# Both score pairs of an attention step ahead of all its maxima pairs on TensorE

## The edit

TensorE's program issues the score pairs of a step one after the other and then the step's maxima pairs. Before, a step with two score pairs went score, maxima, score, maxima. The programs of the engines that read the banks are as they were; the bank of each pair is picked anew, since the picking follows the order of issue.

```diff
                 for e in range(NSTEP):
                     maxes = list(max_pairs_of_step(e)) if n1 else []
                     pairs = len(step_pairs(e))
-                    score_pair(n, g, e, 0, where)
-                    for m in maxes[0:1] if pairs == 2 else maxes:
+                    for i in range(pairs):
+                        score_pair(n, g, e, i, where)
+                    for m in maxes:
                         max_pair(n + 1, g1, m, where)
-                    if pairs == 2:
-                        score_pair(n, g, e, 1, where)
-                        for m in maxes[1:]:
-                            max_pair(n + 1, g1, m, where)
                     if e % PV_EVERY == PV_EVERY - 1:
                         for back in range(LAG + PV_EVERY - 1, LAG - 1, -1):
```

## The program it belongs to

```python
q = _layernorm((x @ Wq.T).reshape(N, L, H, D).transpose(0, 2, 1, 3), gq, bq)
k = _layernorm((x @ Wk.T).reshape(N, L, H, D).transpose(0, 2, 1, 3), gk, bk)
v = (x @ Wv.T).reshape(N, L, H, D).transpose(0, 2, 1, 3)
scores = jnp.where(causal, jnp.einsum('nhld,nhmd->nhlm', q, k), NEG)
out = jnp.einsum('nhlm,nhmd->nhld', softmax(scores), v)
x = x + out.transpose(0, 2, 1, 3).reshape(N, L, EMB) @ Wo.T + bo
# then, on the normalised x, for each expert e of 8:
h = relu(hs @ wi.T + bi + (hs @ lora_A[e].T) @ lora_B[e].T)
out = out + gate[e] * (h @ wo.T + bo)
```

## The kernel as it stood

| | |
|---|---|
| median of three runs | 983.48 us (983.08 to 989.13) |
| profiled execution, its own time | 979.75 us |
| its span | 977.9 us |
| TensorE matmuls busy | 868.1 us (89%) |
| VectorE busy | 672.8 us (69%) |
| ScalarE busy | 562.8 us (58%) |
| GpSimd busy | 380.6 us (39%) |
| 300 to 400 us: TensorE, VectorE, ScalarE busy | 90.58, 77.05, 69.24 us |
| maxima reductions (line 1149), 60 to 640 us | 629, 364.3 us, 113.7 us idle before them |
| exponentials (line 788), 60 to 640 us | 638, 305.8 us, 107.8 us idle before them |

### Its profile

How to read it: one execution, slowest core, us unless ns; L and a number is a source line. 1 busy time by engine, 2 the same in 40 slices (tenths; PEclk the granted TensorE clock), 3 DMA queues, 4 the chain that set the end, 5 groups by cost and what they waited for, 6 DMA issues and landing times. The chain is left out here.

```text
span 977.9 us, 19109 instructions
## 1 busy us (share of the span) xinstructions
PE 868.1 (89%) x6880; PEld 607.9 (62%) x6880; DVE 672.8 (69%) x1366; ACT 562.8 (58%) x1209; POOL 380.6 (39%) x428
## 2 busy tenths in 40 slices
PE   1689889988888998898998998899999999999996
PEld 1655555545545555555555543468888888888885
DVE  7577877677987677978767788556646566465542
ACT  2305667677577667677667757765544454444453
POOL 6114234345235235335335531344443443434332
PEclk9866999999999999999999999999999999999999
DMA  2281524645634655543554464120101011010000
GB/s 75 71 189 45 143 72 126 143 118 137 156 92 102 156 127 145 134 115 97 141 148 132 116 153 161 44 67 25 44 1 45 1 44 44 1 44 1 22 22 22
DMA packets 49772, 86.07 MB, mean 88 GB/s; under 512 B 10640, under 2 KB 12048, under 8 KB 49552
## 3 DMA queue, kind: packets, MB, share of 16 engines
q1 hardware_dynamic: 49680, 84.85, 32.7%
HBM read 46.29 MB, written 38.01 MB: 86 GB/s over the span
## 5 line engine op out<-in xcount | busy, mean ns | idle before, releaser
L1149 DVE TENSOR_REDUCE maxima<-ring 128x1 f32<-128x512 f32 (+3 forms) x640 | 369.8, 630 | 123.7 <-PE ring L529 87.6
L788 ACT ACTIVATE prob<-ring 128x512 f32<-128x512 f32 (+2 forms) x640 | 306.4, 563 | 107.8 <-PE ring L559 107.0
L945 POOL TENSOR_SCALAR_AFFINE_SELECT prob<-prob 128x512 f32<-128x512 f32 x128 | 82.2, 643 | 282.7 <-ACT prob L788 282.6
L519 PE MATMUL ring<-f_k_t,f_q_t 48*128 48x512 f32 (+3 forms) x768 | 145.4, 398 | 45.4 <-ACT prob L788 26.0
L1638 POOL TENSOR_TENSOR h<-h 128x512 f32<-128x512 f32 x64 | 90.1, 1408 | 187.3 <-ACT h L1563 187.3
L559 PE MATMUL ring<-f_q_t,f_k_t 64*128 64x512 f32 (+3 forms) x768 | 151.4, 418 | 8.7 <-ACT prob L788 5.9
L577 PE MATMUL u_ps<-prob,f_v_one 128*32 128x512 f32 (+3 forms) x1536 | 149.4, 508 | 1.2 <-ACT u_sb L773 1.2
L1766 DVE TENSOR_TENSOR h_lo<-h,h_hi 128x512 fp32r<-128x512 f32 x64 | 57.2, 894 | 133.1 <-ACT h_hi L1570 133.1
L519 PEld LDWEIGHTS ring<-f_k_t,f_q_t 48*128 48x128 f32 x768 | 76.6, 194 | 91.5 <-ACT f_v_one L751 23.6
L559 PEld LDWEIGHTS ring<-f_q_t,f_k_t 64*128 64x128 f32 x768 | 69.9, 188 | 82.1 <-issue 35.5
L1559 ACT ACTIVATE h<-h_ps,f_bias_in 128x512 f32<-128x512 f32 x64 | 44.0, 687 | 84.0 <-PE h_ps L1468 84.0
(11 more groups left out here) (200 smaller groups left out, 1611.9 us busy)
## 6 DMA issues: line engine op xcount, KB each, us to landing
spill_dram<-turned_hi SPq DMA_DIRECT2D x64, 256.0 KB, 3.5
f_q_t<-spill_dram SPq DMA_DIRECT2D x64, 192.0 KB, 3.8
f_k_t<-spill_dram SPq DMA_DIRECT2D x64, 192.0 KB, 4.6
spill_dram<-turned_lo SPq DMA_DIRECT2D x64, 128.0 KB, 3.2
u_dram<-u_sb SPq DMA_DIRECT2D x32, 256.0 KB, 2.0
v_in<-u_dram SPq DMA_DIRECT2D x16, 256.0 KB
r_in<-r_dram SPq DMA_DIRECT2D x16, 256.0 KB
y_dram<-f_v_one SPq DMA_DIRECT2D x16, 256.0 KB, 2.1
```

What stands on the lines that cost most here:

```text
L519: last = nc.tensor.matmul(to[parity][:, i * w:(i + 1) * w], q_t[rows, g % 2, slab, qt * P:(qt + 1) * P], k_t[rows, g % 2, slab, k0:k0 + w] ...
L788: nc.scalar.activation(prob[:, e % P_RING, parity, s0:s1, 0:w], bank(where, "scores", 2 * pair + parity)[:, 0:(s1 - s0) * w].rearrange("p ...
L945: nc.gpsimd.affine_select(out=tile, in_=tile, compare_op=ALU.is_ge, fill=0.0, base=0, pattern=[[0, HG], [1, P]], channel_multiplier=-1).th ...
L1149: nc.vector.tensor_reduce(maxima[qb][:, slot - KPB * qb, h0:h0 + 2 * many - 1:2], bank(where, "max", 2 * m + parity)[:, 0:many * w].rearra ...
```

## On the chip

The edit cost 0.6% of the run time.

The changed kernel takes 987.2 us at the median of 20 runs (982.49 to 996.77), the kernel before 981.42 us at the median of 20 runs beside them (977.54 to 989.13). The ratio is 1.006, with a 95% interval of 1.0038 to 1.0081. Eight more runs of the changed kernel in a later series gave 1.0059 (1.0032 to 1.0087). So the change costs 0.6%, some 6 us.

The account below looks back on a forecast made before the run. The prediction took TensorE to bound the attention, about 580 of the 978 us. It counted 3 us of longer waits for maxima as the cost of the change and forecast 986 us, range 973 to 1002.

Parts of the forecast that it names:

- the fourth pair still waits for the first bank that ScalarE gives back: Two-pair steps: the fourth pair, a maxima pair in both orders, still needs the first bank ScalarE frees; no size given.
- the earlier second score pair gains ScalarE nothing: Step shown: ScalarE starts at 318.45 on the first score pair in both orders, busy 2.07 us without a gap.
- VectorE gets its first maxima pair about 0.24 us later and most of that is hidden: Step shown: VectorE's reductions end at about 321.35 for 321.11; value products or projection matmuls hide most of the delay.
- the 37 waits for VectorE, 15.1 us, grow by 0.24 us each: Where TensorE already waits for a maximum: if so, 9 us in all, and 3 us if a third reaches the end.
- the term of 3 us: Time added to the whole kernel by longer TensorE waits for maxima; all 120 two-pair steps in full would make 29 us.
- the 26.0 us of waits on the exponentials stay nearly whole: TensorE's waits on ScalarE's exponentials in the attention, 26.0 us, were to stay nearly whole.
- The rival, 972 us by fewer waits on exponentials: Banks come free in the order wanted: exponential waits fall some 11 us, for 972 us; chance of over 1% faster 0.2.

## Looking back

### Why the prediction was nearly right, and where a step of it failed

The prediction was 986 us with a range of 973 to 1002, "within 1%" the likeliest, and the time was 987.2 us, 0.6% over the kernel before. The direction came out; the size did in part by luck, and the reason for it did not. The forecast counted 3 us from a median of three runs, 983.48 us; 20 runs give 981.42 us, and the change cost 5.8 us, about twice the 3. The sum came so close because the base was 2 us too high.

The attention runs in 16 units, numbered from 0 like the 12 steps of each; the first 15 also make the row maxima of the unit that follows. In these a step with two score pairs (read by ScalarE, for exponentials) also has two maxima pairs (read by VectorE, for row maxima). Each of the four pairs of matmuls goes into two PSUM banks of a ring of seven; the fourth is a maxima pair in either order. Step lengths are means over six units at the full TensorE clock.

The main cause of the measured outcome: at step 5 of 11 of 15 units the fourth pair of matmuls takes a PSUM bank of the step's own first maxima pair, and so waits for VectorE's first reduction of the step. With both score pairs ahead that reduction starts 0.43 us later, and the step is 3.32 us long for 2.90. With the alternating order put back at step 5 alone the step was 2.89 us again and a unit fell from 35.04 to 34.68 us, where the kernel before has 34.63; at like granted clock (one straight line in the mean clock through all runs, with a level for each kernel) it took some 4.3 us less than the changed kernel, whose loss at like clock is 7.2 us. In units 1, 5 and 9 the fourth pair of step 5 does not depend on that reduction; there it starts 1.75 us into the step and the step takes 3.18 us, before and after the change. With the changed order on the banks of the kernel before, in which step 6 has the same dependence, step 5 took 3.67 us and step 6 4.21 us for 3.74, and the kernel 1005.39 us, some 20 us over the kernel before at like clock.

Point by point:

- That the fourth pair still waits for the first bank that ScalarE gives back: right at steps 1, 7, 8 and 9: averaged over units 1 to 13, the fourth pair starts 1.21, 1.38, 1.34 and 1.30 us into the step, before the change 1.21, 1.38, 1.33 and 1.26 us. It was wrong at step 5 in the 11 units, where ScalarE is late with the stores of the transposes and VectorE's release decides, and before the change at step 6 too (a wait of 0.60 us for VectorE in unit 6). The one step from which the prediction was read, step 7, waits for ScalarE.
- That the earlier second score pair gains ScalarE nothing: right, averaged over units 1 to 13 the exponentials of step 5 end 3.07 us into the step in both kernels, those of step 7 at 2.70 us.
- That VectorE gets its first maxima pair about 0.24 us later and most of that is hidden: right at step 7, 0.24 us to the hundredth, and nothing of it came out. At step 5 of unit 6 it was 0.43 us, and none of it was hidden.
- That the 37 waits for VectorE, 15.1 us, grow by 0.24 us each, of which a third, 3 us, reaches the end: this is the step that failed, in its size and in its form. The waits fell to 24, in all 13.1 us. What grew was one step of 11 units, by 0.42 us, in full: an estimate of 4.6 us from this step alone, one and a half times the term of 3 us. In these units steps 3 and 4 added 0.19 us, and step 6 gave 0.17 us back, so that the growth of a unit, 0.41 us, stayed near that of the one step.
- That the 26.0 us of waits on the exponentials stay nearly whole: they grew to 35.0 us. At step 4 the first maxima pair now waits for an exponential (0.48 us in unit 6) where the second score pair had waited 0.18 us for VectorE.
- The rival, 972 us by fewer waits on exponentials, did not come about for that reason. A gain through banks there was all the same, at step 6: grouping step 5 alone made that step 0.28 us shorter, and took back the whole loss of step 5 (980.99 us, ratio 1.0011).

What stays open is the 0.19 us of steps 3 and 4. Step 4 ends with transposes that wait for GpSimd's scaling of queries and keys. In the profile of the changed kernel that scaling ends 0.21 us later in the unit than before, at the median of units 1 to 13 (11.97 for 11.76 us), and the sum of squares on VectorE that feeds it starts 0.11 us later (6.29 for 6.18 us), behind the reductions of step 1. With the old order at steps 4 and 5 the two steps stayed at 6.39 us, and with the new order at step 5 alone at 6.22 us, near the 6.21 us of the kernel before; so the order at other steps than 4 and 5 makes them longer. On the old banks they took 6.52 us and the scaling ended at 11.96 us, so the new picks are not needed for it. No run put steps 0 and 1 back alone; that these make the difference is argued from the trace and not shown.

By the Trainium skill, PSUM — Partial Sum Buffer, "PSUM: the matmul accumulator", a core has eight banks of 2 KiB per partition. The form 128x512 f32 of the profile fills such a bank, and the kernel holds seven in the ring and one for the value products; that there is no ninth, no run here shows. So the wait of step 5 could not be met with one more bank.

### What to carry to other kernels

Swapping two independent pieces of work on the bounding engine cost nothing here where the next wait had the same releaser as before; look at that releaser at every step of the unit and not at one, since the step whose releaser differs set most of the price. Where buffers are picked by a model at build time, a change of order is also a change of buffers: take the two apart by holding the buffers, as the run on the old banks did (there the new order cost some 20 us at like clock, with banks picked for it 7 us). And lengths of like stretches at the full clock, and runs compared at like mean clock, told here what the medians of a dozen runs could not.

### What the hardware showed that was not expected

TensorE's granted clock falls to half, 1.2 of 2.4 GHz, for short stretches in the middle of the attention, at other places in each profile. The view of windows of the second profile with step 5 alternating, around one of them (busy time of each engine, granted clock, DMA share, GB/s):

```profile
265.00:270.90 5.90, 3.98 (x52) 2.76 (x50) 5.19 (x11) 3.54 (x10) 3.24 (x3) 1.00 0.25 87
270.90:274.30 3.40, 3.11 (x18) 1.11 (x22) 3.33 (x10) 1.74 (x5) 1.50 (x2) 0.50 0.04 13
274.30:280.00 5.70, 4.94 (x38) 2.91 (x31) 4.07 (x7) 4.21 (x8) 1.65 (x4) 1.00 0.02 6
```

The columns are the busy times of TensorE, its weight loads, VectorE, ScalarE and GpSimd. TensorE was busy for two thirds of the stretch ahead (3.98 of 5.90 us), and 18 of its matmuls fall into the slow 3.4 us. The levels are those of the Trainium skill, TensorE: Matmul & The Clock Gate, "What's actually happening", 1.2 and 2.4 GHz, and the trace agrees (0.50 and 1.00 granted). Runs of one and the same kernel went from 976.83 us at a mean granted clock of 0.976 to 984.96 us at 0.964. That spread is larger than the effect of this change. The kernel with step 5 alternating had a lower mean clock than the kernel before beside it in both series (0.9655 for 0.9698, 0.9653 for 0.9674); whether its order brings that about was not tried.
